# Counting edges by groups of 14 rows instead of 16, and first products in passes, in a graph attention layer

## What was changed

Windows hold 14 rows and the sources are cut into 9 blocks of 139, so there are 126 keys and 139 places; a group has five chunks; 90 windows make 30 full rounds, and the special last round is gone. The window number of a row comes from a multiplication and a shift in place of a shift, which is two more operations of VectorE on the 125 x 330 destinations. The first M product goes chunk by chunk in three passes, high by high first; the first A and B product each go in three passes over all chunks. The log counts in DRAM have 1260 rows of 1251, and the last tile of them is loaded, masked and stored back by its 98 rows. 23 in place of 20 warming matmuls run at the start, each of 278 columns in place of 314.

```diff
-J = 6
+J = 5
-WIN = 16
+WIN = 14
+BLK = 9
+KEYS = WIN * BLK
 NW = (N + WIN - 1) // WIN
 KW = 3
-ROUNDS = (NW + KW - 1) // KW
-LAST_KW = NP // WIN - (ROUNDS - 1) * KW
+ROUNDS = NW // KW
-BLK = P // WIN
 SB = (N + BLK - 1) // BLK
 SBP = SB + SB % 2
+WIN_MUL = (1 << BLK_SHIFT) // WIN + 1
-PACK = 64
+PACK = 128
-WARM = 20
+WARM = 23
-PICKS_AT, SUMS_AT, MEAN_AT, SQUARES_AT, VAR_AT, SCALE_AT, RELU_AT, BACK_AT = 3, 5, 10, 11, 15, 18, 19, ...
+PICKS_AT, SUMS_AT, MEAN_AT, SQUARES_AT, VAR_AT, SCALE_AT, RELU_AT, BACK_AT = 3, 6, 11, 12, 17, 20, 21, ...
...
-            step(nc.vector.tensor_scalar(dw_i[:, :], dst_i[:, :], WIN.bit_length() - 1, None, ALU.arith_shift_right))
+            step(nc.vector.tensor_copy(dwf[:, :], dst_i[:, :]))
+            step(nc.vector.tensor_scalar(dw_i[:, :], dwf[:, :], float(WIN_MUL), None, ALU.mult))
+            step(nc.vector.tensor_scalar(dw_i[:, :], dw_i[:, :], BLK_SHIFT, None, ALU.arith_shift_right))
...
+            def by_passes(out, a, b, m, start):
+                mine = slice(m * P, (m + 1) * P)
+                first, second = sorted((a, b))
+                for n, (a_half, b_half) in enumerate(((w_hi, w_hi), (w_lo, w_hi) if first == a else (w_hi, w_lo),
+                                                      (w_hi, w_lo) if first == a else (w_lo, w_hi))):
+                    if n == 0:
+                        pe.wait_ge(w_hi_done, second - 1)
+                    else:
+                        pe.wait_ge(w_lo_done, (first if n == 1 else second) - 1)
+                    for c in range(KT):
+                        last = nc.tensor.matmul(out, a_half[a][:, c, mine], b_half[b][:, c, :],
+                                                start=start and n == 0 and c == 0, stop=False, skip_group_check=True)
+                return last
...
-            for c in range(1, KT):
-                pe.wait_ge(first_lo, 2 * c + 2)
-                for m in range(KT):
-                    last = chunk_of(bps[m][:, :], QM, KM, 0, m, c, False, c == KT - 1)
+            for c in range(KT):
+                k_at, q_at = (w_hi[0][:, c, :], w_lo[0][:, c, :]), (w_hi[1], w_lo[1])
+                pe.wait_ge(first_hi, 2 * c + 1)
+                if c == 0:
+                    pe.wait_ge(first_q, 1)
+                for n, (q_half, k_half) in enumerate(((0, 0), (0, 1), (1, 0))):
+                    if n:
+                        pe.wait_ge(first_lo, 2 * c + n)
+                    for m in range(KT):
+                        last = nc.tensor.matmul(bps[m][:, :], q_at[q_half][:, c, m * P:(m + 1) * P], k_at[k_half],
...
-                            last = nc.tensor.matmul(bank[:, k * SB:(k + 1) * SB], hot[:, slot, j, 0, 0:P],
+                            last = nc.tensor.matmul(bank[0:KEYS, k * SB:(k + 1) * SB], hot[:, slot, j, 0, 0:KEYS],
                                                     hot[:, slot, j, 1, 0:SB], start=False, stop=False,
                                                     skip_group_check=True)
...
-                sp.dma_start(logs[:, :], dram["L"][bass.ds(t * P, P), 0:N]).then_inc(logs_in, 16)
+                sp.dma_start(logs[0:rows, :], dram["L"][bass.ds(t * P, rows), 0:N]).then_inc(logs_in, 16)
...
-            "L": r32("log_counts", [NP, BLK * SB]),
+            "L": r32("log_counts", [NW * WIN, BLK * SB]),
```

More of the change, by code:

```diff
@@ L35 @@
 WIN_SLOTS = SLOTS + 2
-WIN = 16
+WIN = 14
+BLK = 9
+KEYS = WIN * BLK
 NW = (N + WIN - 1) // WIN
 KW = 3
-ROUNDS = (NW + KW - 1) // KW
-LAST_KW = NP // WIN - (ROUNDS - 1) * KW
-assert 1 <= LAST_KW <= KW
+ROUNDS = NW // KW
+assert NW % KW == 0 and KEYS <= P
 LOG_SLOTS = 4
-BLK = P // WIN
 SB = (N + BLK - 1) // BLK
@@ L49 @@
 BLK_MUL = (1 << BLK_SHIFT) // SB + 1
+WIN_MUL = (1 << BLK_SHIFT) // WIN + 1
+assert all((n * WIN_MUL) >> BLK_SHIFT == n // WIN for n in range(N)) and N * WIN_MUL < 1 << 24
 assert all((n * BLK_MUL) >> BLK_SHIFT == n // SB for n in range(N)) and N * BLK_MUL < 1 << 24
-PACK = 64
+PACK = 128
 assert CH // J < PACK and CH * PACK < 1 << 24
@@ L162 @@
     LO_AT[_n] = max(LO_AT[_n], LO_AT[_n - 1] + (LOADS[_n][0] != KM))
-PICKS_AT, SUMS_AT, MEAN_AT, SQUARES_AT, VAR_AT, SCALE_AT, RELU_AT, BACK_AT = 3, 5, 10, 11, 15, 18, 19, AT[("B", H - 2, KT - 1)] + 1
+PICKS_AT, SUMS_AT, MEAN_AT, SQUARES_AT, VAR_AT, SCALE_AT, RELU_AT, BACK_AT = 3, 6, 11, 12, 17, 20, 21, AT[("B", H - 2, KT - 1)] + 1
 M0_AT = AT[("M", H - 1, KT - 1)] + 1
@@ L272, in store_logs @@
                 sp.wait_ge(logs_done, r + 1)
-                kw = KW if r < ROUNDS - 1 else LAST_KW
-                rows = dram["L"][r * KW * WIN:(r * KW + kw) * WIN, :].rearrange("(k d) (a c) -> (d a) k c", k=kw, a=BLK)
-                sp.dma_start(rows, logs[r % LOG_SLOTS][:, 0:kw, :]).then_inc(logs_stored[r % LOG_SLOTS], 16)
+                rows = dram["L"][r * KW * WIN:(r + 1) * KW * WIN, :].rearrange("(k d) (a c) -> (d a) k c", k=KW, a=BLK)
+                sp.dma_start(rows, logs[r % LOG_SLOTS][0:KEYS, :, :]).then_inc(logs_stored[r % LOG_SLOTS], 16)
             def load_part(n, k):
@@ L355, in gpsimd @@
             for w in range(WIN_SLOTS):
-                iota(win_iota[:, w, 0, 0:P], [[1, P]], w * P).then_inc(win_keys, 1)
+                iota(win_iota[:, w, 0, 0:KEYS], [[1, KEYS]], w * KEYS).then_inc(win_keys, 1)
             pool.wait_ge(vals_done, 1)
@@ L362, in gpsimd @@
                 pool.wait_ge(win_done, (w - WIN_SLOTS) // KW + 1)
-                iota(win_iota[:, w % WIN_SLOTS, 0, 0:P], [[1, P]], w * P).then_inc(win_keys, 1)
+                iota(win_iota[:, w % WIN_SLOTS, 0, 0:KEYS], [[1, KEYS]], w * KEYS).then_inc(win_keys, 1)
         def scalar(act):
@@ L450, in scalar @@
                     act.wait_ge(logs_stored[r % LOG_SLOTS], 16 * (r // LOG_SLOTS))
-                kw = KW if r < ROUNDS - 1 else LAST_KW
-                nc.scalar.activation(logs[r % LOG_SLOTS][:, 0:kw, :].rearrange("p k c -> p (k c)"),
-                                     wbank[r % 2][:, 0:kw * SB], ACT.Ln, bias=tiny[:, :], scale=COUNT_SCALE
+                nc.scalar.activation(logs[r % LOG_SLOTS][0:KEYS, :, :].rearrange("p k c -> p (k c)"),
+                                     wbank[r % 2][0:KEYS, 0:KW * SB], ACT.Ln, bias=tiny[0:KEYS, :], scale=COUNT_SCALE
                                      ).then_inc(logs_done, 1)
@@ L627, in vector @@
             for r in range(ROUNDS):
-                for w in range(KW * r, min(KW * r + KW, NW)):
+                for w in range(KW * r, KW * r + KW):
                     one_hots(w)
@@ L705, in work @@
                         turn_h(0)
-                    product(bps[m][:, :], SM, LM, h, m, h == 0, h == H - 1).then_inc(b_part, 1)
+                    if (h, m) == (0, 0):
+                        last = by_passes(bps[m][:, :], loaded(SM, 0), loaded(LM, 0), 0, True)
+                    else:
+                        last = product(bps[m][:, :], SM, LM, h, m, h == 0, h == H - 1)
+                    last.then_inc(b_part, 1)
                     if (h, m) == (H - 1, KT - 1):
@@ L716, in work @@
                     a, b = (QM, KM) if kind == "M" else (VM, LM)
-                    last = product(out[:, :], a, b, h, m, True, True)
+                    if (kind, h, m) == ("A", 0, 0):
+                        last = by_passes(out[:, :], loaded(VM, 0), loaded(LM, 0), 0, True)
+                    else:
+                        last = product(out[:, :], a, b, h, m, True, True)
                 elif kind == "uw":
@@ L739, in tensor @@
                 nc.tensor.matmul(wbank[0][:, 0:2 * SB], zero16[:, 0:P], zero16[:, 0:2 * SB], start=True, stop=True)
-            pe.wait_ge(first_hi, 1)
-            pe.wait_ge(first_q, 1)
-            for m in range(KT):
[L744 to L753, removed]
-            for c in range(1, KT):
-                pe.wait_ge(first_lo, 2 * c + 2)
-                for m in range(KT):
-                    last = chunk_of(bps[m][:, :], QM, KM, 0, m, c, False, c == KT - 1)
-                    if c == KT - 1:
-                        last.then_inc(m0_done, 1)
+            for c in range(KT):
[8 more added lines that the diff above has]
+                        last = nc.tensor.matmul(bps[m][:, :], q_at[q_half][:, c, m * P:(m + 1) * P], k_at[k_half],
+                                                start=c == 0 and n == 0, stop=c == KT - 1 and n == 2,
+                                                skip_group_check=True)
+                        if c == KT - 1 and n == 2:
+                            last.then_inc(m0_done, 1)
                 if c == 1:
@@ L773, in open_bank @@
             def open_bank(r):
-                width = 2 if r < ROUNDS - 1 else LAST_KW * SB
-                return nc.tensor.matmul(wbank[r % 2][:, 0:width], zero16[:, 0:P], zero16[:, 0:width], start=True,
+                return nc.tensor.matmul(wbank[r % 2][:, 0:2], zero16[:, 0:P], zero16[:, 0:2], start=True,
                                         stop=False, skip_group_check=True)
@@ L781, in tensor @@
                 bank = wbank[r % 2]
```

(17 more changed lines are left out.)

## What the kernel has to compute

```python
h = relu(layernorm(x))                                   # x: 1250 x 512, 41250 edges, dst sorted
q, k, v = (h @ W + b for each of q, k, v)                # 4 heads of 512
alpha = einsum(q[dst], k[src]) / sqrt(512)               # one per edge and head
attn = softmax of alpha over the edges of one dst
agg = segment_sum(attn * v[src], dst)
x_attn = agg + h @ Wskip + bskip
t = x_attn @ Wlin + blin + x_attn[:, :512]
out = x + gamma * (t - mean) / sqrt(var + 1e-5) + beta
```

## Where the time went without the edit

| what | value |
|---|---|
| time, median of 3 runs | 991.71 us (990.83 to 992.91) |
| the profiled execution's own time | 991.43 us |
| its span in the trace | 989.7 us |
| TensorE matmul, busy | 978.5 us (99%) |
| VectorE, busy | 617.6 us (62%) |
| ScalarE, busy | 326.9 us (33%) |
| chain that ended last, TensorE's share | 95% |
| of it in the count matmuls | 3% |
| count matmuls, times | 474, from 40.0 to 176.4 us |
| count windows, one-hot operations | 79, 79 |
| granted clock of TensorE | 1.00 in each stretch of the first 200 us |

### Profiler output for the unedited kernel

The page is one execution under the profiler, slowest core; times in us unless marked ns, Lnnn a source line. Parts: engine busy times, 40 slices in busy tenths (PEclk is TensorE's granted clock), DMA queues, the critical chain, the costliest instruction groups (busy, mean ns, idle before and its releaser), DMA issues.

```text
span 989.7 us, 14619 instructions
## 1 busy us (share of the span) xinstructions
PE 978.5 (99%) x5017; PEld 816.0 (82%) x5017; DVE 617.6 (62%) x910; ACT 326.9 (33%) x475; POOL 87.9 (9%) x147
## 2 busy tenths in 40 slices
PE   8999999999999999999999999999999999999997
PEld 5888888888788888788888888888888888888886
DVE  6998988346466666573455656545555662566766
ACT  5465755223122222332222223222222332323342
POOL 3001110005000000010000001011000000050240
PEclk9999999999999999999999999999999999999999
DMA  9696743321244444331333234123233300523334
GB/s 320 226 339 203 238 151 123 112 98 77 73 149 141 135 152 157 112 111 53 96 105 105 83 102 153 42 90 101 87 83 100 105 0 0 178 82 105 105 100 135
DMA packets 79170, 122.03 MB, mean 123 GB/s; under 512 B 8415, under 2 KB 59865, under 8 KB 74518
## 3 DMA queue, kind: packets, MB, share of 16 engines
q1 hardware_dynamic: 54246, 98.20, 31.0%
q10 hardware_dynamic: 23184, 13.38, 5.0%
q0 software_dynamic: 1696, 9.90, 2.8%
HBM read 71.45 MB, written 23.78 MB: 96 GB/s over the span
## 4 chain that ended last, share of the span: by engine, by line
PE 95%; DVE 1%; DMA 1%; ACT 1%; SPq 1%; issue 1%; DVEq 0%; ACTq 0%
PE wps L89 17%; PE wps L90 17%; PE wps L91 17%; PE sps L90 9%; PE sps L91 9%; PE sps L89 9%; PE wbank L790 3%; PE prod L89 3%; PE prod L90 2%; PE prod L91 2%; PE bps L89 2%; PE bps L90 1%; PE bps L91 1%; DMA raw<-in_Wl 1%; PE sps L1132 0%
## 5 line engine op out<-in xcount | busy, mean ns | idle before, releaser
L90 PE MATMUL sps<-hT_lo,qt_hi 128*128 128x512 f32 (+1 forms) x480 | 168.7, 351 | 0.0
L91 PE MATMUL sps<-hT_hi,qt_lo 128*128 128x512 f32 (+1 forms) x480 | 168.4, 351 | 0.0
L89 PE MATMUL sps<-hT_hi,qt_hi 128*128 128x512 f32 (+1 forms) x480 | 168.1, 350 | 0.0
L89 PE MATMUL wps<-g_hi,pt_hi 128*128 128x512 f32 (+1 forms) x400 | 156.2, 391 | 0.9 <-DVE pt_lo L1314 0.9
L90 PE MATMUL wps<-g_lo,pt_hi 128*128 128x512 f32 (+1 forms) x400 | 156.1, 390 | 0.0
L91 PE MATMUL wps<-g_hi,pt_lo 128*128 128x512 f32 (+1 forms) x400 | 155.7, 389 | 0.0
L1286 DVE CUSTOM_DVE_ANT_0 sps<-sps,logs_in 128x1250 f32<-128x1250 f32 x40 | 58.7, 1468 | 110.3 <-PE sps L91 95.8
L1179 ACT CAST pt_hi<-by_col 128x768 fp32r<-128x768 f32 x80 | 57.9, 728 | 180.0 <-DMA by_col<-blocks 154.2
L1314 DVE TENSOR_TENSOR pt_lo<-by_col,pt_hi 128x768 fp32r<-128x768 f32 x80 | 67.8, 848 | 72.3 <-ACT pt_hi L1179 71.7
L1298 DVE STREAM_TRANSPOSE blocks<-probs 128x768 f32<-128x768 f32 x80 | 101.5, 1299 | 18.0 <-ACT probs L1164 18.0
L89 PEld LDWEIGHTS sps<-hT_hi,qt_hi 128*128 128x128 f32 x480 | 90.6, 189 | 14.1
(11 more groups left out here) (236 smaller groups left out, 1456.4 us busy)
## 6 DMA issues: line engine op xcount, KB each, us to landing
logs_in<-log_counts SPq DMA_DIRECT2D x40, 625.0 KB, 3.9
by_col<-blocks SPq DMA_DIRECT2D x80, 96.0 KB, 2.4
by_col<-blocks ACTq DMA_DIRECT2D x80, 96.0 KB, 2.7
log_counts<-logs_in SPq DMA_DIRECT2D x10, 625.0 KB, 3.0
log_counts<-log_round SPq DMA_DIRECT2D x26, 235.5 KB, 4.4
by_col<-blocks SPq DMA_DIRECT2D x80, 64.0 KB, 2.3
by_col<-blocks ACTq DMA_DIRECT2D x80, 64.0 KB, 2.4
raw<-in_Wv SPq DMA_DIRECT2D x4, 1024.0 KB, 9.0
```

The costliest lines, as they stand in the source:

```text
L89: nc.tensor.matmul(out, l_hi, r_hi, start=start, stop=False, skip_group_check=True)
L90: nc.tensor.matmul(out, l_hi, r_lo, start=False, stop=False, skip_group_check=True)
L91: return nc.tensor.matmul(out, l_lo, r_hi, start=False, stop=stop, skip_group_check=True)
```

## Forecast, written ahead of the run

TensorE was taken to bound the kernel throughout, through streamed columns and a few short waits. 991.7 - 5.2 (columns) + 0.3 (more rounds) - 1.2 (early waits) - 0.2 (o_a) = 985.4 us, range 983.2 to 988.4.

## Measured

Run time went up by 0.74%.

| | before | after |
|---|---|---|
| time, median | 992.1 us (6 runs) | 998.98 us (6 runs) |
| ratio, 95% interval | | 1.0074 [1.0064, 1.0085] |
| the profiled execution's own time | 991.43 us | 998.87 us |
| its span | 989.7 us | 997.1 us |
| count matmuls, first and last start | 40.0 to 176.4 us | 39.0 to 183.8 us |

The change made the kernel slower by 0.74%, 6.9 us by the medians and 7.4 us by the two profiled executions, where 6.3 us less were forecast. The whole loss lies in the count stage: it begins 1.0 us earlier and ends 7.4 us later.

The account below looks back on a forecast made before the run.

Parts of the forecast that it names:

- The step that failed: VectorE in the count stage: shorter one-hots, 90 taking about 77 us against 87, so VectorE should keep up.
- The opening statement: Whole kernel: TensorE bounds it, busy 978.5 of 989.7 us, so its streamed columns and few short waits count.
- if each window still needs one group: Count stage: condition, for windows of 14 rows, on 474 matmuls of 157 columns becoming 450 of 139.
- The columns, 5.2 us less: Count matmuls on TensorE: 61.0 ns each instead of 68.9, so their sum goes from 32.7 to 27.5 us.
- the 0.3 us that three more rounds give back: Count stage: three more rounds add 0.3 us to the time.
- The two early waits: TensorE's waits of 0.7 us (first product's second chunk) and 0.5 us (low half of Wl) should go: 1.2 us less.
- The wait of 0.4 us behind o_a: TensorE's wait behind ScalarE's o_a copy may go or come back elsewhere; half taken, 0.2 us less.
- The way to end slower: Count rounds: TensorE catches up with VectorE's one-hots and splits, waits 0.4 us in 30 rounds, 12 us, 997 us; slower 0.02.

## Looking back

### Why the prediction was wrong

**What happened.** The changed kernel took 998.98 us, 0.74% or about 7 us more than the kernel before, because TensorE now waits in the count stage for the in-order queue of VectorE, and in places for its own. Each window of counts costs VectorE's queue 1.36 us of register work (a load, a division, a remainder, a loop with counted waits), however short its one-hot operation is; TensorE's queue loads a register and runs a loop for each window as well, and half of the starts of its loads are 1.06 to 1.36 us apart. The change makes 90 windows out of 79 and shortens the work between them: a round of three windows and 12 product matmuls went from 4.10 to 3.78 us, and three windows need 4.1 us of VectorE's queue. With more rounds for the same products there are also more of these short rounds, 22 in place of 16, up to four in a row. That a more even deal of the products would hide the queue's work was not tested.

With the register work taken out of both queues and one group per window the changed kernel took 987.59 us, 0.50% under the kernel before; with the same edits of the queues the kernel before stayed where it was (992.02 us, ratio 1.0002). In steps, by the ratios and each uncertain by about 2 us: holding every window to one group gave back 2.6 us, freeing VectorE's queue 3.5 us, and freeing TensorE's queue 6.2 us. The steps were taken in this order; another order was not tried. The last step says more of the run before it than of the changed kernel: in that run's profile a single register load of 3.1 us on TensorE's queue held TensorE up for 3.4 us, and half clock followed, while the changed kernel's own profile has no load over 1.18 us on that queue and only 1.7 us of waits for it. So that the two queues together are the cause is shown; how the loss is split between them is not.

**Where the time went in the profiles.** From the first to the last count matmul the stage took 144.8 us in place of 136.4. Read from the distances of the starts, the count matmuls were held up by 11.2 us in 37 places, against 0.3 us before (the listed waits, 5.9 and 1.7 us, are smaller because they are counted from a matmul's modelled end). The same 432 product matmuls took 103.5 us in place of 101.5, for 6.8 us went by at the 1.2 GHz level; opening the banks took 0.4 us more, and the columns of the count matmuls 5.0 us less. With both queues free the hold-ups were 2.3 us. The clock is not what decides: one of the six executions had a mean granted clock of 0.999, as the kernel before had in its profile, and still took 998.26 us.

**The step that failed** is the one by which VectorE keeps up because 90 one-hots of about 860 ns take about 77 us, against 87 before. The sizes are right: 884 ns measured each and 78.6 us in all. But they are busy times of the engine, and the pace was not set by them. In the kernel before, neighbouring one-hots start 1.36 us apart with an operation of 1.15 us, and its line on the page already had 7.2 us of idle time released by "issue". The distance of the starts, times 90, is 122 us, in place of 107 for 79 windows, and 36 us of VectorE's other operations fall between the first and the last one-hot in both kernels. Before, 107 and 36 us fitted into 132 us, since the queue prepares a window while VectorE works at another operation (behind one of 2.3 us, two one-hots follow 0.80 us apart); with the same 11 us of overlap the changed kernel needs an estimated 148 us, more than the stage had, and its one-hots took 147 us from first to last. With the busy times, 79 and 36 us, the same sum gives 115 us and hides it. The opening statement, that only TensorE's columns and a few short waits count, fell with it, and TensorE's own queue had no term at all.

**The condition "if each window still needs one group"** was named and not priced. One of the 90 windows, 46, touches six chunks, and a group now holds five. Its second group has to wait for the slot that the first still holds; VectorE loses the work it had done ahead (4.2 us of standing), TensorE waits 1.1 and 1.6 us, and 6.8 us at the 1.2 GHz level go with it. About 0.7 us of the second wait belong to a register load that took 1.05 us in place of 0.31; windows made to take a second group elsewhere had waits of 1.1 and 0.8 us. With two such windows more the kernel was 8.4 us slower, 4.2 us each; with the second group taken away it was 2.6 us faster.

**The columns, 5.2 us less, and the 0.3 us that three more rounds give back:** right. A count matmul takes 60.7 ns from start to start where it is not held up, 61.0 was forecast, and without the hold-ups the count matmuls took 5.0 us less. The weight load of the narrower matmul did not set a floor. Opening the banks took 0.4 us more.

**The two early waits, 1.2 us less:** about right. Both are gone, and the first count matmul starts at 39.0 in place of 40.0 us; in the other profiles of the changed kernel's variants it starts between 38.2 and 39.8 us. Two small things go the other way: behind 23 warming matmuls in place of 20 the first product starts 0.5 us later (at 6.87 in place of 6.33 us), and TensorE waits 0.2 us for ScalarE's uw_rows. The narrower warming matmuls are the shorter ones as long as they run alike, 232 against 261 ns from start to start; but the kernel before ran its last five at 133 ns, the pace of the upper clock level, and the changed kernel none.

**The wait of 0.4 us behind o_a:** gone in the profile.

**The way to end slower** was seen in kind: TensorE catches up with VectorE's one-hots and waits, 12 us in all, 997 us. That is near the 11.2 us of hold-ups and the 999 us that were measured, but the size is luck: it was put together as 0.4 us in each of 30 rounds, and what came were 37 hold-ups of up to 1.7 us, some of them from a second group and from the lower clock. The sentence beside it, that the shorter one-hots speak against it, is the same error again. It was given 2 chances in 100, and only VectorE's side of it was seen.

**What the change is worth by itself:** 4.4 us by the medians of the two runs with free queues and 5.2 us by their ratios, against the 6.3 us of the forecast. That holds with the sixth chunk of window 46 left out; a kernel with free queues that makes the whole count was not run, and the second group cost 3.2 us where only VectorE's queue was free. The profiled run of the changed kernel with free queues still had 1.7 us of loss to the clock, which would fill most of the difference; that was read from one profile, not tested.

### What to carry to other kernels

Where an engine runs short operations with addresses, counts or waits held in registers, cost them by the distance of their starts in a stretch where nothing else comes between, never by their busy time. Here that distance times the new number of operations, together with the engine's other work and held against the time of the stage, would have shown that the stage gets too short. Look at the shortest rounds too: a mean over the stage hides that three windows need 4.1 us where the round lasts 3.78. Do it for every engine's queue that repeats the register work, the consumer's as well as the producer's, and look at idle time marked "issue" as the sign that there is no slack. And when a change makes a rare second pass possible, find out in the inputs whether it occurs, and what it waits for: a buffer bound to the item, rather than to the pass, costs all the work done ahead.

### What the runs showed of the hardware

- A register load from on-chip memory took 0.31 us as a rule, and had a tail: the longest was 1.05 us on TensorE's and 1.14 us on VectorE's queue in the kernel before, and 2.6 to 3.1 us in the three 14-row runs with VectorE's queue freed, each time between 70.9 and 72.8 us (shortest, median and longest on TensorE's queue in one of them: 295, 312 and 3107 ns). Where both queues held loads there, both were long: 3.1 and 2.9 us in one run, 2.6 and 2.7 us in another. What stretches them was not tested. The Trainium skill, "DMA: Bandwidth & Descriptors", Latency and other measured facts, gives a `tensor_load` a floor of about 600 ns; for these loads from on-chip memory the traces have 295 ns.
- A compare-and-branch is recorded with 43 ns on VectorE's queue and 64 ns on TensorE's, and the next instruction of the queue starts 77 and 122 ns after it. The Trainium skill, "Advanced Engine Details and Errata", Control Flow Timing, has it at about 108 ns, which lies between the two distances. It was not the dear part of a window: the load, 306 ns, and the two groups of register operations behind it, 197 and 129 ns, are more.
- The clock of TensorE fell to the 1.2 GHz level in the middle of the count stage in the profile of every run with 14-row windows, nine times in all, and in neither of the two with 16-row windows. Seven times TensorE had just waited, or was in a second wait, with the longest of 1.1 us and more (in one run a wait of 3.4 us before 74.8 us, and half clock from 74.7 us on). In the run with both queues freed it fell at 79.3 us behind a wait of only 0.3 us and some 1.2 us of very small products (4 rows by 2 columns, and 4 columns), and once in the run with two more second groups, at 82.7 us, behind waits of 0.7 us and the same products; the kernel before has them at 78.4 us and kept its clock. In that run with two more second groups, waits of 1.10 and 0.84 us came twice, at 88 to 90 us with a fall of the clock and at 160 to 162 us without. What decides is open.
